# Two of 25 gather columns picked by ScalarE, with addresses made 32 at a time and attributes turned a chunk early

## The chip, the core and the metric

The kernel runs on one core of a Trainium2 chip. The metric is the device time of one execution in microseconds; less is better. Times of the kernel before are three runs and one execution under the profiler.

## What is computed

The reference is a graph network with two layers over 12,500 nodes of 96 features and 400,000 edges of 32 attributes; edges are sorted by their target `dst`.

```python
def _egnn_conv(x, src, dst, edge_attr, W_msg, W_edge, W_root, b):
    msg = x[src] @ W_msg + edge_attr @ W_edge
    agg = jax.ops.segment_max(msg, dst, num_segments=x.shape[0])
    agg = jnp.where(jnp.isneginf(agg), 0.0, agg)
    return agg + x @ W_root + b
h = jnp.maximum(_layernorm(x, axis=-1), 0.0)
c1 = leaky_relu(_egnn_conv(h,  src, dst, edge_attr, W1_msg, W1_edge, W1_root, b1))
c2 = leaky_relu(_egnn_conv(c1, src, dst, edge_attr, W2_msg, W2_edge, W2_root, b2))
return x + c2
```

## The kernel before

Everything is fp32. A node pass makes `feat_t`, the features with nodes along the columns (97 x 12,500, in SBUF, the last row ones for the bias), and writes `msg_table[layer]`, the product of the features with `W_msg`, to HBM. Then an edge pass makes the message of every edge and its running maximum, and a second node pass collects the maxima. This happens once per layer: norm pass, edge pass 0, mid pass, edge pass 1, final pass.

**The edge pass.** Partition p holds the edges 3125p to 3125p + 3124. They go in 125 chunks of T = 25 columns, so a chunk is 25 x 128 edges. Three slots (RING) hold the tiles of three chunks; the loop body is three chunks, with 41 iterations of it in all (the first written out) and a rest of two chunks. In a chunk

- **SP** (SyncE's queue) loads `ids` (the chunk's `src`), `picks` (the `src` of the last column, on one partition, in `ids_loads`) and `attr`, and stores `run`;
- **POOL** gathers 24 (TG) columns: each is one indirect DMA that brings 128 rows of `msg_table` into `rows` (line 386). Before a chunk it waits until the messages of the chunk three back are made;
- **ScalarE** makes the 25th column in another way: `pick` reads 32 edge sources from `picks` into 32 registers (`act.load`, line 702, a TENSOR_LOAD), and then for each of the 32 makes the address from the register (line 704, one register instruction) and copies one column of `feat_t`, 96 x 1, into `pick_t` (line 705). A chunk has four such batches: two stand before the copy of `pen` (line 721) and of the turned attributes (lines 724 to 727), two behind them;
- **TensorE** turns the chunk's attributes by seven transposes into the PSUM banks `turn_a` and `turn_b` (line 520), in layer 0 counts a histogram (`histogram`, line 507), waits for ScalarE's copies into `attr_t` and for the gathers, and then makes the messages in seven groups of up to four columns (QUADS): attributes by `w_blocks` (line 540), plus the gathered rows by the identity (line 543). In the last group it waits for `picked`, and multiplies `pick_t` by `w_msgs` (line 548);
- **VectorE** takes the running maximum over the 25 columns, one instruction each (line 958); in layer 0 it also makes the one-hot tiles of the histogram (lines 935, 938).

Each engine's order is the order of the code; semaphores alone couple them. `wait_slot` is a wait that is left out where its count is not positive; `apart` is one more semaphore instruction that only carries waits (lines 82 and 237 are theirs). ScalarE's order in a chunk before is: 64 picks, `pen`, wait for `turned`, three attribute copies, 64 picks.

Of the kernel before, what the change touches and what calls it, by code (L numbers as in the profile page):

```python
# [17 lines left out]


# [1 line left out]

# [1 line left out]

# [10 lines left out]
P = 128  # L34
N, D = 12500, 96
E, DE = 400000, 32
# [21 lines left out]
T = 25  # L58
RING = 3
CHUNKS = EPP // T  # L60
FULL, LEFT = divmod(CHUNKS, RING)
LAST = LEFT - 1
PICKED = 1
TG = T - PICKED
BATCH = 32
QUADS = [(4 * g, min(4, T - 4 * g)) for g in range((T + 3) // 4)]
NQ = len(QUADS)
# [28 lines left out]
def build(nc, x, src, dst, edge_attr, w_msg, w_edge, w_root, bias, out):  # L96
    with ExitStack() as ctx:  # L97
# [29 lines left out]
        ident = sb("ident", [P, P])  # L127
# [7 lines left out]
        penalty = sb("penalty", [P, EPP])  # L135
# [300 lines left out]
        def _(pe):  # L436
# [72 lines left out]
                mm.then_inc(hist_done, 1)  # L509

            def edge_pass(ph, layer):
                def step(i, slots=RING, last=False):
                    for c in range(slots):
                        k = RING * i + c

                        pe.wait_ge(ph.attr_loaded[c], 16 * (i + 1))
                        wait_slot(pe, ph.copied, 3 * k)
                        for g, (t, n) in enumerate(QUADS):
                            into = turn_a if g < 4 else turn_b
                            tr = pe.transpose(into[0:n * DE, (g % 4) * P:(g % 4 + 1) * P],  # L520
                                              attr[:, c, t * DE:(t + n) * DE], ident[:, :])
                            if g in (3, NQ - 1):
                                tr.then_inc(ph.turned, 1)
                        if layer == 0 and not (last and c == LAST):
                            histogram(k)

# [4 lines left out]
                        for g, (t, n) in enumerate(QUADS):  # L531
# [9 lines left out]
                                      start=True, stop=False)  # L541
                            if rest:
                                mm = pe.matmul(to[:, 0:rest * D], ident[:, :], rows[:, c, t * D:(t + rest) * D],  # L543
                                               start=False, stop=True)
                            for u in range(max(t, TG), t + n):
                                if u == TG:
                                    pe.wait_ge(ph.picked, k + 1)
                                mm = pe.matmul(to[:, (u - t) * D:(u - t + 1) * D],  # L548
                                               pick_t[:, c, (u - TG) * P:(u - TG + 1) * P], w_msgs[layer][:, :],
                                               start=False, stop=True)  # L550
                            mm.then_inc(ph.msg_ready, 1)

                step(0)
                with pe.Fori(1, FULL) as i:
                    step(i)
# [39 lines left out]
        def _(act):  # L595
# [98 lines left out]
                with act.Fori(1, NSTEPS) as it:  # L694
                    step(it)

            ids_of = [act.alloc_register(f"pick{n}") for n in range(BATCH)]

            def pick(ph, c, first, last):

                for at in range(first, last, BATCH):
                    act.load(ids_of, picks[0:1, c, at:at + BATCH])
                    for n in range(BATCH):
                        node = act.snap(ids_of[n], min_val=0, max_val=N - 1)
                        ins = act.copy(pick_t[:, c, at + n:at + n + 1], feat_t[0:D, bass.ds(node, 1)])  # L705
                return ins

            def edge_pass(ph, turned, setup=None):
                def step(i, slots=RING):
                    for c in range(slots):  # L710
                        k = RING * i + c

                        wait_slot(act, ph.msg_ready, NQ * (k - RING + 1))
                        act.wait_ge(ph.picks_loaded[c], 16 * (i + 1))
                        apart(act)
                        pick(ph, c, 0, PICKED * P // 2)
                        if setup is not None and isinstance(k, int) and k == 0:
                            setup()

                        wait_slot(act, ph.columns, T * (k - RING + 1))  # L720
                        act.copy(pen[:, c, :], penalty[:, bass.ds(T * k, T)]).then_inc(ph.pen_ready, 1)

                        act.wait_ge(ph.turned, 2 * k + 1)
                        act.copy(attr_t[:, c, 0:4 * P], turn_a[:, 0:4 * P]).then_inc(ph.copied, 1)  # L724
                        act.wait_ge(ph.turned, 2 * k + 2)
                        act.copy(attr_t[:, c, 4 * P:(NQ - 1) * P], turn_b[:, 0:(NQ - 5) * P]).then_inc(ph.copied, 1)
                        act.copy(attr_t[0:DE, c, (NQ - 1) * P:NQ * P], turn_b[0:DE, (NQ - 5) * P:(NQ - 4) * P]
                                 ).then_inc(ph.copied, 1)
                        pick(ph, c, PICKED * P // 2, PICKED * P).then_inc(ph.picked, 1)

                act.wait_ge(turned, NT * NG)
                step(0)
                with act.Fori(1, FULL) as i:
                    step(i)
                step(FULL, LEFT)

            norm_pass()

# [292 lines left out]
```

## Time and profile before

| | |
|---|---|
| median of 3 runs | 7896.71 us (7891.11 to 7897.71) |
| profiled execution | 7905.36 us, span of the core 7903.6 us |
| PE, PEld busy | 3542.4 us, 2268.6 us |
| VectorE busy | 2892.3 us |
| ScalarE busy | 3685.2 us |
| POOL busy | 5913.8 us |
| granted TensorE clock, mean | 0.67 |

Busy time counts each engine's instructions as a union, so overlapping copies count once. Register instructions and TENSOR_LOAD are not in it; they are read with a view of their source line, where they stand as ACTq (ScalarE's sequencer) or DVEq (VectorE's). "issue" as a releaser is time in which an engine waited for nothing that the profile shows.

### The profile page before, as it was taken

The numbers are of one execution on the slowest core, as the hardware profiler recorded it, in microseconds if no ns is written. First come the engines' busy times: TensorE is split into PE (matmuls) and PEld (weight loads), VectorE is DVE, ScalarE is ACT, GpSimd is POOL, SyncE is SP. The second block draws the span as 40 slices with busy tenths as digits, with TensorE's granted clock in tenths as the row PEclk, the third lists the DMA queues.
The fourth block names the chain that finished last, engine by engine and source line by source line (L and its number), as shares of the span: only waits on it lengthen the run. The fifth ranks groups of instructions, "written<-read, shape, count | busy, mean of one in ns | idle before, by whom it ended". The sixth has DMA issues, their size and how long they took to land. (4 is left out here: it accounts for less than half of the span.)

```text
span 7903.6 us, 123956 instructions
## 1 busy us (share of the span) xinstructions
PE 3542.4 (45%) x12882; PEld 2268.6 (29%) x12882; DVE 2892.3 (37%) x7095; ACT 3685.2 (47%) x33142; POOL 5913.8 (75%) x6254
## 2 busy tenths in 40 slices
PE   5454444544445444444644344343433434343343
PEld 4333333333333333333532222222222222222223
DVE  5544444444444444444322222222222222222222
ACT  4444444444444444444344444444444444444441
POOL 6777777777777777777777777777777777777776
PEclk9666666666666666666666666666666666666665
DMA  3333333333333333333323333333333333333333
GB/s 106 96 99 92 97 93 97 96 94 98 93 97 92 97 99 93 97 92 97 85 81 97 92 98 92 96 92 97 99 92 96 92 97 96 93 98 92 96 90 103
DMA packets 359316, 750.36 MB, mean 95 GB/s; under 512 B 182440, under 2 KB 195196, under 8 KB 326716
## 3 DMA queue, kind: packets, MB, share of 16 engines
q0 software_dynamic: 198528, 305.34, 17.6%
q1 hardware_dynamic: 150448, 422.60, 15.3%
q10 hardware_dynamic: 9612, 16.35, 0.7%
q14 instruction: 714, 5.85, 0.2%
q8 instruction: 14, 0.23, 0.0%
HBM read 422.02 MB, written 321.80 MB: 94 GB/s over the span
## 5 line engine op out<-in xcount | busy, mean ns | idle before, releaser
L386 POOL DMA_INDIRECT rows<-msg_table,ids x6000 | 5686.0, 948 | 1855.4 <-issue 1842.0
L705 ACT COPY pick_t<-feat_t 96x1 f32 x32000 | 3310.9, 191 | 2171.5 <-issue 2171.5
L958 DVE SCALAR_TENSOR_TENSOR run<-run,pen,bank 128x96 f32<-128x96 f32 x6250 | 1968.2, 315 | 4737.7 <-PE bank L543 4383.5
L540 PE MATMUL bank<-w_blocks,attr_t 128*128 128x384 f32 (+1 forms) x3500 | 1691.8, 571 | 3305.0 <-DMA rows<-msg_table,ids 3223.3
L540 PEld LDWEIGHTS bank<-w_blocks,attr_t 128*128 128x128 f32 (+1 forms) x3500 | 768.9, 234 | 3950.3 <-issue 3522.6
L543 PE MATMUL bank<-rows,ident 128*128 128x384 f32 x3000 | 1457.9, 573 | 0.0
L724 ACT COPY attr_t<-turn_a 128x512 f32<-128x512 f32 x250 | 146.5, 586 | 1724.6 <-PE turn_a L520 1724.6
L543 PEld LDWEIGHTS bank<-rows,ident 128*128 128x128 f32 x3000 | 695.7, 232 | 556.6 <-issue 286.2
L507 PE MATMUL spare_bank<-hot 128*125 128x100 bf16 x3125 | 362.8, 308 | 885.2 <-DVE hot L938 885.2
L507 PEld LDWEIGHTS spare_bank<-hot 128*125 128x125 bf16 x3125 | 342.6, 228 | 921.1 <-DVE hot L938 920.7
L935 DVE TENSOR_TENSOR hot<-iota_bank,node_p 128x3125 bf16<-128x3125 f32 x125 | 426.6, 3413 | 10.4 <-issue 10.3
L938 DVE TENSOR_TENSOR hot<-iota_bank,node_j 128x2500 bf16<-128x2500 f32 x125 | 344.0, 2752 | 0.0
L418 POOL DMA_INDIRECT node_in<-run_rows,end_ids x200 | 193.5, 968 | 65.9 <-issue 54.3
L520 PE MATMUL turn_a<-ident,attr 128*128 128x128 f32 x1000 | 151.6, 273 | 1.1 <-ACT msg_out L648 0.7
L473 PE MATMUL bank<-w_root,feat_t 97*125 97x96 f32 x400 | 100.3, 436 | 78.4 <-DVE node_in L837 78.4
L520 PE MATMUL turn_b<-ident,attr 128*128 128x128 f32 x750 | 123.4, 274 | 0.0
L520 PEld LDWEIGHTS turn_a<-ident,attr 128*128 128x128 f32 x1000 | 118.8, 148 | 1.6 <-ACT msg_out L648 0.9
L473 PEld LDWEIGHTS bank<-w_root,feat_t 97*125 97x125 f32 x400 | 95.2, 325 | 82.8 <-DVE node_in L837 82.7
L548 PE MATMUL bank<-w_msg,pick_t 96*128 96x96 f32 x500 | 115.4, 312 | 0.0
L462 PE MATMUL bank<-w_msg,feat_t 96*125 96x96 f32 x400 | 98.8, 433 | 1.4 <-ACT feat_t L638 1.4
L837 DVE TENSOR_TENSOR node_in<-node_in,bank 125x480 f32<-125x480 f32 x40 | 26.2, 654 | 199.1 <-DMA node_in<-run_rows,end_ids 199.1
L462 PEld LDWEIGHTS bank<-w_msg,feat_t 96*125 96x125 f32 x400 | 95.6, 326 | 2.6 <-issue 2.1
(96 smaller groups left out, 751.2 us busy)
## 6 DMA issues: line engine op xcount, KB each, us to landing
run_rows<-run SPq DMA_DIRECT2D x248, 1200.0 KB, 4.5
attr<-in_edge_attr SPq DMA_DIRECT2D x250, 400.0 KB, 3.3
rows<-msg_table,ids POOLq DMA_INDIRECT x6000, 2.5
msg_table<-msg_out ACTq DMA_DIRECT2D x40, 234.4 KB
out<-msg_out ACTq DMA_DIRECT2D x20, 234.4 KB
rows<-in_x SPq DMA_DIRECT2D x20, 210.0 KB
msg_out<-in_x SPq DMA_DIRECT2D x20, 210.0 KB
ids<-in_src SPq DMA_DIRECT2D x250, 12.5 KB, 1.7
```

What stands on the lines that cost most here:

```text
L386: pool.indirect_dma_start(out=rows[:, c, t * D:(t + 1) * D], out_offset=None, in_=table, in_offset=bass.IndirectOffsetOnAxis(ap=ids[:, c, ...
L418: pool.indirect_dma_start(out=node_in[:, b, j * D:(j + 1) * D], out_offset=None, in_=run_rows, in_offset=bass.IndirectOffsetOnAxis(ap=end_ ...
L462: mm = pe.matmul(bank[b % 2][0:NP, j * D:(j + 1) * D], feat_by_tile[0:D, GT * q + j, :], w_msgs[layer][:, :], start=True, stop=True)
L473: mm = pe.matmul(to[0:NP, j * D:(j + 1) * D], feat_by_tile[:, GT * q + j, :], w_roots[layer][:, :], start=True, stop=True)
L507: mm = pe.matmul(spare_bank[0:NP, 0:NODES], hot_p[:, t, :], hot_j[:, t, :], start=(t == 0), stop=(t == T - 1))
L520: tr = pe.transpose(into[0:n * DE, (g % 4) * P:(g % 4 + 1) * P], attr[:, c, t * DE:(t + n) * DE], ident[:, :])
L540: pe.matmul(to, attr_t[0:n * DE, c, g * P:(g + 1) * P], w_blocks[layer][0:n * DE, 0:n * D], start=True, stop=False)
L543: mm = pe.matmul(to[:, 0:rest * D], ident[:, :], rows[:, c, t * D:(t + rest) * D], start=False, stop=True)
L705: ins = act.copy(pick_t[:, c, at + n:at + n + 1], feat_t[0:D, bass.ds(node, 1)])
L935: dve.tensor_tensor(hot_p, iota_bank[:, 0:NP].unsqueeze(1).to_broadcast([P, T, NP]), node_p[:, bass.ds(T * k, T)].unsqueeze(2).to_broadcas ...
L938: dve.tensor_tensor(hot_j, iota_bank[:, 0:NODES].unsqueeze(1).to_broadcast([P, T, NODES]), node_j[:, bass.ds(T * k, T)].unsqueeze(2).to_br ...
L958: dve.scalar_tensor_tensor(out=run[:, c, t * D:(t + 1) * D], in0=was, scalar=pen[:, c, t:t + 1], in1=bank[BANK_OF[g]][:, s * D:(s + 1) * D ...
```

## The change

Three edits. PICKED goes from 1 to 2: ScalarE picks the last two columns of a chunk, so POOL gathers 23; `picks` and `pick_t` are twice as wide, and TensorE's sixth group has one picked column among its four. In `pick`, the 32 addresses of a batch are made first, and the 32 copies follow. And a chunk's attributes are turned by TensorE, and copied out by ScalarE, at the chunk before: ScalarE's order in a chunk is now `pen`, 256 picks without a break, the attribute copies of the next chunk. The wait for `consts_made` in layer 0 (`setup`) now stands ahead of the first chunk.

```diff
-PICKED = 1
+PICKED = 2
 TG = T - PICKED
...
+                def turn_attr(i, c):
+                    k = RING * i + c
+                    pe.wait_ge(ph.attr_loaded[c], 16 * (i + 1))
+                    wait_slot(pe, ph.copied, 3 * k)
...
                 def step(i, slots=RING, last=False):
                     for c in range(slots):
                         k = RING * i + c
-                        pe.wait_ge(ph.attr_loaded[c], 16 * (i + 1))
-                        wait_slot(pe, ph.copied, 3 * k)
...
+                        if not (last and c == LAST):
+                            turn_attr(*((i, c + 1) if c + 1 < RING else (i + 1, 0)))
                         if layer == 0 and not (last and c == LAST):
                             histogram(k)
...
+                turn_attr(0, 0)
                 step(0)
...
                 for at in range(first, last, BATCH):
+                    batch = next(batches)
+                    ids_of = [act.alloc_register(f"pick{batch}_{n}") for n in range(BATCH)]
                     act.load(ids_of, picks[0:1, c, at:at + BATCH])
-                    for n in range(BATCH):
-                        node = act.snap(ids_of[n], min_val=0, max_val=N - 1)
-                        ins = act.copy(pick_t[:, c, at + n:at + n + 1], feat_t[0:D, bass.ds(node, 1)])
+                    nodes = [act.snap(r, donate=True, min_val=0, max_val=N - 1) for r in ids_of]
+                    picked = [feat_t[0:D, bass.ds(node, 1)] for node in nodes]
+                    for column in picked:
+                        act.lower_ap(column)
+                    for n, column in enumerate(picked):
+                        ins = act.copy(pick_t[:, c, at + n:at + n + 1], column)
...
+                def attr_out(k, c):
+                    wait_slot(act, ph.msg_ready, NQ * (k - RING + 1))
+                    act.wait_ge(ph.turned, 2 * k + 1)
+                    act.copy(attr_t[:, c, 0:4 * P], turn_a[:, 0:4 * P]).then_inc(ph.copied, 1)
...
+                        wait_slot(act, ph.columns, T * (k - RING + 1))
+                        act.copy(pen[:, c, :], penalty[:, bass.ds(T * k, T)]).then_inc(ph.pen_ready, 1)
+
                         wait_slot(act, ph.msg_ready, NQ * (k - RING + 1))
                         act.wait_ge(ph.picks_loaded[c], 16 * (i + 1))
                         apart(act)
-                        pick(ph, c, 0, PICKED * P // 2)
...
-                        pick(ph, c, PICKED * P // 2, PICKED * P).then_inc(ph.picked, 1)
+                        pick(ph, c, 0, PICKED * P).then_inc(ph.picked, 1)
+                        if not (last and c == LAST):
+                            attr_out(k + 1, (c + 1) % RING)
```

**The order on ScalarE, in a batch of picks.** The engine is ScalarE (ACT), in the first chunk of layer 0; a row "ISA" at line 704 or 716 is the register instruction that makes addresses. Before:

```order
L702 TENSOR_LOAD picks
L704 ISA
L705 COPY pick_t<-feat_t 96x1
L704 ISA
L705 COPY pick_t<-feat_t 96x1
L704 ISA
L705 COPY pick_t<-feat_t 96x1
L704 ISA
```

and so on until 32 copies are made. With the change:

```order
L712 TENSOR_LOAD picks
L716 ISA x11
L718 COPY pick_t<-feat_t 96x1 x32
L712 TENSOR_LOAD picks
L716 ISA x11
L718 COPY pick_t<-feat_t 96x1 x32
```

A batch had 32 register instructions, one ahead of each copy; it has eleven, which make three addresses each (the last one two), all ahead of the first copy.

**The order on ScalarE, between two chunks.** The rows start at the last batch of the first chunk of layer 0 and end in the first batch of the second. With the change:

```order
L712 TENSOR_LOAD picks
L716 ISA x11
L718 COPY pick_t<-feat_t 96x1 x32
L726 COPY attr_t<-turn_a 128x512
L728 COPY attr_t<-turn_b 128x256
L729 COPY attr_t<-turn_b 32x128
L737 COPY pen<-penalty 128x25
L712 TENSOR_LOAD picks
L716 ISA x11
L718 COPY pick_t<-feat_t 96x1 x32
```

Before, the copies of `pen` and `attr_t` stood between the second and the third batch of their own chunk; there are now eight batches from one such place to the next, and the attribute copies are those of the chunk to come.

**The order on TensorE, at the end of one chunk and the start of the next.** With the change, in layer 0:

```order
L547 MATMUL bank<-w_blocks,attr_t 128x384
L550 MATMUL bank<-rows,ident 128x288
L555 MATMUL bank<-w_msg,pick_t 128x96
L547 MATMUL bank<-w_blocks,attr_t 128x96
L555 MATMUL bank<-w_msg,pick_t 128x96
L521 MATMUL turn_a<-ident,attr 128x128 x4
L521 MATMUL turn_b<-ident,attr 128x128 x2
L521 MATMUL turn_b<-ident,attr 32x128
L509 MATMUL spare_bank<-hot 125x100 x25
```

The sixth group takes three columns from the gathered rows and one from the picks, the seventh one from the picks; the transposes behind them (L521) are of the chunk after the one whose histogram and messages follow.

## Rows read from the trace of the kernel before

**Rows 1.** The page's groups: line engine op names xcount | busy, mean ns | idle before, releaser.
```profile
L386 POOL DMA_INDIRECT rows<-msg_table,ids x6000 | 5686.0, 948 | 1855.4 <-issue 1842.0
L705 ACT COPY pick_t<-feat_t 96x1 f32 x32000 | 3310.9, 191 | 2171.5 <-issue 2171.5
L958 DVE SCALAR_TENSOR_TENSOR run<-run,pen,bank 128x96 f32<-128x96 f32 x6250 | 1968.2, 315 | 4737.7 <-PE bank L543 4383.5
L540 PE MATMUL bank<-w_blocks,attr_t 128*128 128x384 f32 (+1 forms) x3500 | 1691.8, 571 | 3305.0 <-DMA rows<-msg_table,ids 3223.3
L724 ACT COPY attr_t<-turn_a 128x512 f32<-128x512 f32 x250 | 146.5, 586 | 1724.6 <-PE turn_a L520 1724.6
```

**Rows 2.** Timeline, POOL, in a chunk of layer 0: start us, length us, xcount [idle before].
```profile
2004.96 0.94 POOL L386 DMA_INDIRECT rows<-msg_table,ids  x1 [0.30 <-issue]
2006.21 0.94 POOL L386 DMA_INDIRECT rows<-msg_table,ids  x1 [0.30 <-issue]
2007.46 0.95 POOL L386 DMA_INDIRECT rows<-msg_table,ids  x1 [0.31 <-issue]
```

**Rows 3.** Timeline, ScalarE, the same stretch.
```profile
2004.86 3.27 ACT L705 COPY pick_t<-feat_t 96x1 f32 x32 [1.90 <-issue]
2010.21 0.39 ACT L705 COPY pick_t<-feat_t 96x1 f32 x3 [2.09 <-issue]
2010.79 2.96 ACT L705 COPY pick_t<-feat_t 96x1 f32 x29 [0.19 <-issue]
2015.64 3.27 ACT L705 COPY pick_t<-feat_t 96x1 f32 x32 [1.89 <-issue]
2027.09 0.59 ACT L724 COPY attr_t<-turn_a 128x512 f32<-128x512 f32 x1 [7.96 <-PE turn_a L520]
```

**Rows 4.** ScalarE's register instructions by source line: duration ns min/median/max, first and last start.
```profile
L702 ACTq TENSOR_LOAD <-picks x1000: 1938/1961/3443, 93.6 to 7740.6; - x167
L704 ACTq FUSED_REGOPS  x32000: 44/44/56, 95.8 to 7745.6; - x199
L721 ACTq FUSED_REGOPS  x240: 57/66/71, 186.7 to 7667.6; - x120
L723 ACTq FUSED_REGOPS  x240: 42/43/43, 186.8 to 7667.7; - x120
```

**Rows 5.** Timeline, ScalarE, last but one chunk of layer 0: picks, then `pen`.
```profile
3789.67 0.69 ACT L705 COPY pick_t<-feat_t 96x1 f32 x6
3790.26 0.21 ACT L721 COPY pen<-penalty 128x25 f32<-128x25 f32 x1
```

**Rows 6.** Timeline, ScalarE, first chunk of layer 1.
```profile
4008.33 0.21 ACT L721 COPY pen<-penalty 128x25 f32<-128x25 f32 x1
4008.44 0.57 ACT L724 COPY attr_t<-turn_a 128x512 f32<-128x512 f32 x1
4008.92 0.37 ACT L726 COPY attr_t<-turn_b 128x256 f32<-128x256 f32 x1
4009.18 0.25 ACT L727 COPY attr_t<-turn_b 32x128 f32<-32x128 f32 x1
```

**Rows 7.** Source lines 702 and 704 in 4008 to 4010 us.
```profile
L702 ACTq TENSOR_LOAD <-picks x1: 1961/1961/1961, 4008.3 to 4008.3; - x1
L704 ACTq FUSED_REGOPS  x2: 44/44/44, 4008.0 to 4008.1; - x2
```

**Rows 8.** VectorE in the norm pass: the loop's register instruction (L818), and what started after it.
```profile
L818 DVEq ALU_OP  x1: 40/40/40, 28.1 to 28.1; - x1
L801 DVE TENSOR_SCALAR node_in<-rows,moments,rstd x2: 325/326/327, 28.0 to 28.2; 125x96 f32<-125x96 f32 x2
L782 DVE BATCH_NORM_AGGREGATE moments<-stats x5: 148/149/175, 28.5 to 28.7; 125x2 f32<-125x6 f32 x5
```

**Rows 9.** Source lines 705 and 543 by layer, and 724: first and last start.
```profile
L705 ACT COPY pick_t<-feat_t x16000: 187/191/194, 95.9 to 3837.8; 96x1 f32 x198
L543 PE MATMUL bank<-rows,ident x1500: 486/486/847, 125.5 to 3847.6; 128*128 128x384 f32 x188
...
L705 ACT COPY pick_t<-feat_t x16000: 187/191/193, 3999.7 to 7745.7; 96x1 f32 x198
L543 PE MATMUL bank<-rows,ident x1500: 486/486/847, 4033.2 to 7754.4; 128*128 128x384 f32 x188
...
L724 ACT COPY attr_t<-turn_a x250: 572/586/587, 113.6 to 7734.8; 128x512 f32<-128x512 f32 x125
```

More of the change, by code:

```diff
@@ L20 @@
 from contextlib import ExitStack
+import itertools
 import numpy as np
@@ L511, in edge_pass @@
             def edge_pass(ph, layer):
+                def turn_attr(i, c):
+                    k = RING * i + c
+                    pe.wait_ge(ph.attr_loaded[c], 16 * (i + 1))
+                    wait_slot(pe, ph.copied, 3 * k)
+                    for g, (t, n) in enumerate(QUADS):
+                        into = turn_a if g < 4 else turn_b
+                        tr = pe.transpose(into[0:n * DE, (g % 4) * P:(g % 4 + 1) * P],
+                                          attr[:, c, t * DE:(t + n) * DE], ident[:, :])
+                        if g in (3, NQ - 1):
+                            tr.then_inc(ph.turned, 1)
                 def step(i, slots=RING, last=False):
@@ L514, in step @@
                         k = RING * i + c
-                        pe.wait_ge(ph.attr_loaded[c], 16 * (i + 1))
-                        wait_slot(pe, ph.copied, 3 * k)
[L518 to L523, printed above, removed]
+                        if not (last and c == LAST):
+                            turn_attr(*((i, c + 1) if c + 1 < RING else (i + 1, 0)))
                         if layer == 0 and not (last and c == LAST):
@@ L543, in step @@
                                 mm = pe.matmul(to[:, 0:rest * D], ident[:, :], rows[:, c, t * D:(t + rest) * D],
-                                               start=False, stop=True)
+                                               start=False, stop=(t + n <= TG))
                             for u in range(max(t, TG), t + n):
@@ L549, in step @@
                                                pick_t[:, c, (u - TG) * P:(u - TG + 1) * P], w_msgs[layer][:, :],
-                                               start=False, stop=True)
+                                               start=False, stop=(u == t + n - 1))
                             mm.then_inc(ph.msg_ready, 1)
+                turn_attr(0, 0)
                 step(0)
@@ L715, in step @@
                         apart(act)
-                        pick(ph, c, 0, PICKED * P // 2)
[L717 to L728, printed above, removed]
-                        pick(ph, c, PICKED * P // 2, PICKED * P).then_inc(ph.picked, 1)
+                        pick(ph, c, 0, PICKED * P).then_inc(ph.picked, 1)
+                        if not (last and c == LAST):
+                            attr_out(k + 1, (c + 1) % RING)
                 act.wait_ge(turned, NT * NG)
+                if setup is not None:
+                    setup()
+                attr_out(0, 0)
                 step(0)
@@ L734, in edge_pass @@
                     step(i)
-                step(FULL, LEFT)
+                step(FULL, LEFT, last=True)
             norm_pass()
```

8 lines of the change are left out of this document (6 added, 2 removed).

## The prediction

> **What bounds the kernel now.** I read the page's groups first, then the timeline of one chunk, then ScalarE's register instructions line by line, because the page leaves those out of busy time.
>
> In the groups [rows 1] the largest is POOL's 6000 gathers: 5686.0 us busy and 1842.0 us of "issue", time in which it waits for nothing. Together that is 7528 us of a span of 7903.6 us. The timeline shows the same in small [rows 2]: a gather every 1.25 us, with 0.30 us between two of them and no releaser. So a chunk lasts 24 x 1.25 = 30.0 us, and 250 chunks make the two edge passes. VectorE's groups wait for TensorE's bank, TensorE's for the gathers to land [rows 1]: both follow POOL. ScalarE is idle 7.96 us of a chunk, until TensorE has turned the attributes [rows 3]; over the run that is 1724.6 us [rows 1], some 6.9 us a chunk. That idle time is all the room that ScalarE has before it becomes the bound itself.
>
> **What the change takes from POOL.** One gather of 24: 250 x 1.25 = 313 us, if nothing else ends later. POOL's chunk becomes 23 x 1.25 = 28.8 us.
>
> **What it gives to ScalarE.** Eight batches of 32 picks a chunk in place of four. A batch now is, from its first copy to the next batch's first copy, about 5.2 to 5.45 us: 2010.21 - 2004.86 = 5.35 us with a semaphore instruction in it, 2015.64 - 2010.21 = 5.43 us with a pause of 0.19 us in it [rows 3]. Four make some 21 us, and with `pen` and the attributes that fits into 30 us. Eight at this price would be 42 us. So the question is only how much cheaper the new order makes a batch; to leave POOL the bound, it must come to 28.8 / 8 = 3.6 us or less.
>
> The terms of a batch in the new order:
>
> - *The load.* TENSOR_LOAD takes 1961 ns in the middle of 1000, never under 1938 [rows 4]. It is untouched, and there are eight: 15.7 us a chunk. From the last copy's start of one batch to the first copy of the next there are 1.90 + 0.19 = 2.09 us [rows 3]; less load (1.96) and one address instruction (0.04 [rows 4]), 0.09 us are handing over. Together 2.05 us.
> - *The addresses.* Each of eleven instructions holds three pairs of multiply and add in place of one. L723 has one pair and takes 43 ns, L721 has two and takes 66 [rows 4], so three are about 89 ns. To that comes the step from one instruction to the next. A pair of address and copy follows every (3.27 - 0.19) / 31 = 0.099 us [rows 3], of which the address takes 0.044: the step of both is 0.055. In layer 1 one address instruction, five copies handed over and the start of a load lie within about 0.2 us [rows 6, 7], so a copy costs this sequencer at most some 0.03 us and the address keeps 0.025 to 0.055; I take 0.036. Eleven times 0.125 us is 1.38 us. Before, an address was hidden: the next one was made while a copy ran. Now nothing runs beside the first ten. Bounds: 0.92 us if three pairs cost what one does (0.044 + 0.04), 1.58 us with 0.055 a step.
> - *The copies.* Does a copy follow faster when no address stands before it? Here the trace has a place: where `pen` is copied straight after a pick. The six picks end at 3789.67 + 0.69 = 3790.36, so the last began 0.19 us before, at 3790.17, and `pen` began at 3790.26 [rows 5]: 0.09 to 0.10 us, the pitch that there is with addresses. Layer 1 shows the same with work waiting behind it, `pen` at 4008.33 and the 512-column copy at 4008.44 [rows 6], 0.11 us for 25 columns. So the engine itself, not the address, sets the pitch: 0.097 us. Taking the addresses out of the way gains 2 ns a copy, and their own 1.38 us is then paid in the open.
> - *What lies beside the next load.* Copies that are handed over but have not started run beside the load that follows. At 4008.3 a load began while three copies were waiting, and it still took 1961 ns [rows 6, 7]. For a larger number the nearest row is VectorE's: its loop instruction ran at 28.1 us, after the body's last five aggregates had been handed over, which began at 28.5 us, with a tensor_scalar of 28.2 us waiting too [rows 8]. So six wait at least, and nothing there shows the queue full; I take seven. Then 24 pitches of the 32 copies lie on the path: 24 x 0.097 = 2.33 us.
>
> The Trainium skill ("Advanced Engine Details and Errata", Engine Queue Depths) gives ScalarE a queue of 8; by it one more copy lies beside the load, 0.097 x 8 x 250 = 194 us off my sum. The trace has only the floor of six.
>
> A batch is 2.05 + 1.38 + 2.33 = 5.76 us, longer than now. Eight are 46.1 us. `pen`, the attribute copies and their transposes cost little more: the copies run beside the next chunk's first load, as in layer 1 above, and TensorE has turned the attributes a chunk ahead, so the 6.9 us wait goes. What stays is ScalarE's seven register and wait instructions a chunk at about 0.08 us (0.044 and a step): 0.55 us. Pauses like the 0.19 us within a batch [rows 3], two or three a chunk, I count at nothing: seven waiting copies cover them. At 0.28 us each (the pause and the pitch it breaks), uncovered, they would add up to 0.8 us. **A chunk is 46.6 us on ScalarE**, against 28.8 us on POOL, which then waits for the messages of the chunk three back.
>
> The other edits add nothing there. TensorE gets one 96-column product a chunk and issues the transposes earlier; VectorE's 25 steps of 0.315 us [rows 1] fit many times. SP's load of `picks` has twice the elements, but is issued about three chunks ahead.
>
> **The sum.** ScalarE's first chunk starts when the first attributes are out, about 1 us after 113.6 us [rows 9]: 114.6. Between the layers the last pick was at 3837.8 and the first of layer 1 at 3999.7 [rows 9], 161.9 us; of these 9.8 (to the last message product from gathered rows, 3847.6) were a wait for late gathers, which will be long there, and about 1 less is the start of the next layer: 151. After the last pick 157.9 us remain to 7903.6, less 8.7 for the same reason (7754.4 - 7745.7 [rows 9]): 149. That is 415 us, and 250 x 46.6 = 11,650: a span of 12,065 us. The profiled execution is 1.8 us over its span, and 8.7 us (0.11%) over the median of the three runs; 12,067 less 0.11% gives the forecast, **12,054 us**, 53% slower.
>
> **Rivals.**
>
> *The copies come faster once nothing stands between them.* From the bank, two copies are 0.48 us apart at 512 columns and 0.26 at 256 [rows 6], 0.04 us fixed. If a one-column pick came at 0.04, a batch would be 2.05 + 1.38 + 0.96 = 4.39 us, a chunk 35.7, the run 9,330 us. Against it: `pen` behind a pick took 0.09 to 0.10 with no address between [rows 5], and a pick reads SBUF, not a bank.
>
> The Trainium skill ("ScalarE: Activation LUTs", What ACT_TABLE_LOAD costs) says that back-to-back ACTIVATEs overlap by about 93 ns; with 191 ns a copy, a pitch of 98, which would add 24 x 8 x 250 x 0.001 = 48 us to my sum.
>
> *Nothing runs beside the load.* If a load starts only when the copies have run, 31 pitches count: 2.05 + 1.38 + 3.01 = 6.44, a chunk 52.1, the run 13,430 us. The three waiting copies of layer 1 speak against it.
>
> *POOL stays the bound.* Then the gather's price is gained: 7896.7 - 313 = about 7,585 us. The place is ScalarE's batch, and the point is 3.6 us. After load and hand-over 1.55 us remain for 32 copies and eleven addresses, which is 5 ns a copy with the addresses at 1.38. It takes copies and addresses that hide almost wholly behind one another and the load. The rows show an in-order sequencer whose load holds up all that comes behind it, so I see little for it.
>
> That the change does not do what it says is out: the order shows eight loads a chunk and the addresses ahead.
>
> **How the numbers follow.** My forecast has 0.88; faster copies 0.06, no overlap 0.03, POOL as the bound 0.03 (0.02 faster by more than 0.2%, 0.01 within 0.2%, about what a measurement here can tell from no change). Ends of the forecast: each copy more or less in the queue is 194 us; addresses at 0.92 us give 920 us less, at 1.58 us 400 more; uncovered pauses up to 200 more. Cheap addresses with seven waiting give 11,130; six waiting, dear addresses and some pauses 12,700. The range is 11,100 to 12,700; the rivals lie outside it.
>
> **What would show it.** Right: 64,000 picks, in groups of 32 of about 3.2 us with about 3.3 us of idle time ahead of each (load 1.96, addresses 1.4); 2000 loads of still 1.96 us; ScalarE idle for no engine; VectorE waiting for TensorE, TensorE for `pick_t`; POOL's gathers with long gaps, some 18 us a chunk; the attribute copies without a wait for `turn_a`. Wrong: picks with a pitch near 0.04 us, loads much under 1.9 us, or POOL at a gather every 1.25 us throughout.

## The result, and the profile after

| | before | after |
|---|---|---|
| median of 4 runs | 7895.9 us (7891.11 to 7897.71) | 11,306.01 us (11,294.39 to 11,310.81) |
| ratio | | 1.4318, 95% interval [1.4293, 1.4343] |
| span of the profiled execution | 7903.6 us | 11,292.6 us |
| ScalarE busy, POOL busy | 3685.2, 5913.8 us | 6466.2, 5662.9 us |
| granted TensorE clock, mean | 0.67 | 0.62 |

The change makes the kernel 43% slower; 12,054 us were forecast. The page's groups answer to [rows 1]:

```profile
L718 ACT COPY pick_t<-feat_t 96x1 f32 x64000 | 6128.8, 187 | 4407.8 <-issue 4354.0
L388 POOL DMA_INDIRECT rows<-msg_table,ids x5750 | 5436.4, 945 | 5306.6 <-PE bank L555 3538.1
L976 DVE SCALAR_TENSOR_TENSOR run<-run,pen,bank 128x96 f32<-128x96 f32 x6250 | 1968.1, 315 | 8123.6 <-PE bank L555 6724.5
L555 PE MATMUL bank<-w_msg,pick_t 96*128 96x96 f32 x1000 | 370.4, 474 | 6688.8 <-ACT pick_t L718 6688.8
...
L726 ACT COPY attr_t<-turn_a 128x512 f32<-128x512 f32 x250 | 143.4, 574 | 40.8 <-PE turn_a L521 40.8
```

Read from the bottom: the wait for turned attributes, 1724.6 us before, is 40.8 us; TensorE waits 6688.8 us for ScalarE's picks, VectorE for TensorE, and POOL, which had no releaser before, for TensorE too, 3538.1 us. ScalarE alone waits for almost nothing that the page shows: 4354.0 of the 4407.8 us ahead of its picks are "issue". Where that lies the timeline tells, ScalarE over the end of one chunk and the start of the next (the rows that answer to [rows 3]):

```profile
2005.96 3.06 ACT L718 COPY pick_t<-feat_t 96x1 f32 x32 [2.28 <-issue]
2011.04 3.06 ACT L718 COPY pick_t<-feat_t 96x1 f32 x32 [2.01 <-issue]
2016.10 3.06 ACT L718 COPY pick_t<-feat_t 96x1 f32 x32 [2.00 <-issue]
...
2029.48 0.57 ACT L726 COPY attr_t<-turn_a 128x512 f32<-128x512 f32 x1
2029.96 0.36 ACT L728 COPY attr_t<-turn_b 128x256 f32<-128x256 f32 x1
2030.22 0.25 ACT L729 COPY attr_t<-turn_b 32x128 f32<-32x128 f32 x1
2030.38 0.21 ACT L737 COPY pen<-penalty 128x25 f32 x1
2032.14 3.06 ACT L718 COPY pick_t<-feat_t 96x1 f32 x32 [1.56 <-issue]
2039.13 1.02 ACT L718 COPY pick_t<-feat_t 96x1 f32 x10 [3.92 <-issue]
```

and ScalarE's register instructions by source line (duration min/median/max in ns, first and last start), which answer to [rows 4]: all loads of layer 0, and then the one load of 2011 to 2015 us and the address instructions of 2031 to 2033 us.

```profile
L712 ACTq TENSOR_LOAD <-picks x1000: 1931/1963/3984, 115.7 to 5548.9; - x167
...
L712 ACTq TENSOR_LOAD <-picks x1: 1944/1944/1944, 2013.0 to 2013.0; - x1
...
L716 ACTq FUSED_REGOPS  x11: 61/74/79, 2031.0 to 2032.0; - x11
```

One batch can be put together from these. Copies come every (3.06 - 0.19) / 31 = 0.0925 us. The batch that starts at 2011.04 has its next load at 2013.0, 21 pitches later: 22 copies have begun, **ten still wait when the load begins**, and they run beside it. It is the usual case: in the whole trace ten wait at 1750 of the 1999 loads that follow a batch. The load lasts 1.944 us; then eleven address instructions follow one another at 0.10 us (ten steps from 2031.0 to 2032.0), 1.11 us, and the next batch starts at 2016.10. So a batch is about 2.0 (copies ahead of the load) + 1.97 (load and handing over) + 1.11 (addresses) = 5.08 us. The mean of a chunk is (5548.9 - 115.7) / 999 x 8 = 43.5 us; eight batches of 5.08 are 40.6 of it.

The other 2.9 us: sorted by start, the second load of a chunk averages 3.14 us in the trace (3.92 us of idle time at 2039.13) and the first 2.07, against 1.95 to 1.97 for the other six, 1.3 us a chunk together. The remainder, about 1.6 us, was not measured piece by piece: in it lie the changeover between chunks, pauses of 0.27 us (the 2.28 among gaps of 2.01) and short waits for VectorE and TensorE.

### The profile page after: what moved, and what is told of

The parts are those of the page before. It is cut to its first block, busy times and chain, and to the rows that moved or that the text cites. A ratio compares the mean times of both kernels' runs of the same rounds, so it can differ in the third digit from the quotient of the medians.

```text
span 11292.6 us, 147632 instructions
## 1 busy us (share of the span) xinstructions
PE 3698.8 (33%) x13382; PEld 2536.6 (22%) x13382; DVE 2892.3 (26%) x7095; ACT 6466.2 (57%) x65142; POOL 5662.9 (50%) x6004
## 4 chain that ended last, share of the span: by engine, by line
ACT 55%; issue 25%; ACTq 17%; PE 1%; POOL 1%; DMA 1%; DVE 1%; POOLq 0%; DVEq 0%; SPq 0%
ACT pick_t L718 52%; ACTq L716 14%; ACTq L712 3%; ACT attr_t L726 1%; POOL node_in L420 1%; DMA node_in<-run_rows,end_ids 1%; ACT attr_t L728 1%; PE bank L464 0%; ACT attr_t L729 0%; ACT pen L737 0%; PE bank L555 0%; DVE run L976 0%; DVE node_in L858 0%; DVE node_in L855 0%; PE spare_bank L450 0%
## 5 line engine op out<-in xcount | busy, mean ns | idle before, releaser
L718 ACT COPY pick_t<-feat_t 96x1 f32 x64000 | 6128.8, 187 | 4407.8 <-issue 4354.0
L388 POOL DMA_INDIRECT rows<-msg_table,ids x5750 | 5436.4, 945 | 5306.6 <-PE bank L555 3538.1
L555 PE MATMUL bank<-w_msg,pick_t 96*128 96x96 f32 x1000 | 370.4, 474 | 6688.8 <-ACT pick_t L718 6688.8
L555 PEld LDWEIGHTS bank<-w_msg,pick_t 96*128 96x128 f32 x1000 | 250.0, 310 | 6845.4 <-ACT pick_t L718 6802.8
L547 PE MATMUL bank<-w_blocks,attr_t 128*128 128x384 f32 (+1 forms) x3500 | 1622.5, 552 | 52.7 <-DMA rows<-msg_table,ids 30.8
L550 PE MATMUL bank<-rows,ident 128*128 128x384 f32 (+1 forms) x3000 | 1285.7, 513 | 0.0
L521 PE MATMUL turn_a<-ident,attr 128*128 128x128 f32 x1000 | 265.1, 421 | 2.5 <-ACT attr_t L729 1.4
L521 PEld LDWEIGHTS turn_a<-ident,attr 128*128 128x128 f32 x1000 | 216.5, 243 | 3.9 <-issue 2.3
L521 PE MATMUL turn_b<-ident,attr 128*128 128x128 f32 x750 | 211.7, 421 | 0.0
L726 ACT COPY attr_t<-turn_a 128x512 f32<-128x512 f32 x250 | 143.4, 574 | 40.8 <-PE turn_a L521 40.8
L521 PEld LDWEIGHTS turn_b<-ident,attr 128*128 128x128 f32 x750 | 143.9, 203 | 0.0
## 6 DMA issues: line engine op xcount, KB each, us to landing
ids<-in_src SPq DMA_DIRECT2D x250, 12.5 KB, 5.0
```

What stands on the lines that cost most here:

```text
L388: pool.indirect_dma_start(out=rows[:, c, t * D:(t + 1) * D], out_offset=None, in_=table, in_offset=bass.IndirectOffsetOnAxis(ap=ids[:, c, ...
L547: pe.matmul(to, attr_t[0:n * DE, c, g * P:(g + 1) * P], w_blocks[layer][0:n * DE, 0:n * D], start=True, stop=False)
L555: mm = pe.matmul(to[:, (u - t) * D:(u - t + 1) * D], pick_t[:, c, (u - TG) * P:(u - TG + 1) * P], w_msgs[layer][:, :], start=False, stop=( ...
L718: ins = act.copy(pick_t[:, c, at + n:at + n + 1], column)
```

## The experiments

The theory: ScalarE's sequencer works in order, and what a batch costs is the load, the addresses that no copy covers, and the copies that are not still waiting when the next load begins. Rivals: the load is not what counts, or the hoisted addresses are the whole loss. All runs but the last two are the changed kernel with one thing altered; times are medians, and ratios are to the kernel before on the same chip.

**One address ahead of each copy again.**

```diff
-                    nodes = [act.snap(r, donate=True, min_val=0, max_val=N - 1) for r in ids_of]
...
-                    for n, column in enumerate(picked):
-                        ins = act.copy(pick_t[:, c, at + n:at + n + 1], column)
+                    for n in range(BATCH):
+                        node = act.snap(ids_of[n], donate=True, min_val=0, max_val=N - 1)
+                        ins = act.copy(pick_t[:, c, at + n:at + n + 1], feat_t[0:D, bass.ds(node, 1)])
```

> Theory: a chunk is ScalarE's own serial chain, load + addresses + the copies that do not lie beside the next load. With one address ahead of each copy again (two columns picked, attributes early as in the change), the pitch goes back to 0.099 us and nothing lies beside the load: a batch is 2.05 + 31 x 0.099 + 0.1 = 5.2 us against 5.08 measured in the change, so a chunk is about 1 to 1.5 us longer and the run 11,550 to 11,750 us. Rival (the prediction's working, by which addresses in a block cost more than they give): the run is 1,000 us shorter than the change's, near 10,300 us.

11,304.62 us (11,300.05 to 11,305.3), ratio 1.4323 [1.4299, 1.4347]: the same as the change, outside the range that I had given and far from the rival. Its address instruction by source line, and its timeline on ScalarE:

```profile
L715 ACTq FUSED_REGOPS  x64000: 37/37/43, 118.0 to 11149.0; - x200
```

```profile
2006.67 3.06 ACT L715 COPY pick_t<-feat_t 96x1 f32 x32 [1.87 <-issue]
2011.60 2.14 ACT L715 COPY pick_t<-feat_t 96x1 f32 x22 [1.87 <-issue]
2013.90 1.02 ACT L715 COPY pick_t<-feat_t 96x1 f32 x10 [0.16 <-issue]
```

Each address is hidden behind a copy, at the same pitch of 0.0925 us; but the sequencer gets no lead: over the trace at most one copy waits when a load begins, and 1.87 us of idle time stand at the load. An estimate says why. In the change one address instruction follows another after 0.10 us and lasts 74 ns, 26 ns besides, and handing over a copy takes some 25 ns (batches of 8, below); 37 + 26 + 25 = 88 ns for an address and a copy is hardly less than the engine's 92.5. A batch is 2011.60 - 2006.67 = 4.93 us, and its pauses (0.16) are no longer covered. Hoisting pays 1.11 us of open addresses for ten copies beside the load (0.93 us) and covered pauses: nothing is left. The address here takes 37 ns (44 in the kernel before [rows 4], where the register was not given up to it, `donate`), and the pitch is 0.0925 us in place of 0.099.

**One column.**

```diff
-PICKED = 2
+PICKED = 1
```

> One column picked (POOL gathers 24), addresses in a block and attributes early as in the change. Theory: POOL is the bound again at 24 x 1.25 = 30.0 us a chunk, ScalarE needs 4 x 5.08 + 2.5 = 23 us and waits; the run is within 0.3% of the kernel before, 7,880 to 7,910 us, and the copies of the attributes no longer wait for TensorE. Rival: the early turning or the block of addresses itself costs on the path (a wait of TensorE or SP that the two columns hide): over 8,000 us.

7893.57 us (7889.57 to 7897.33), ratio 1.0 [0.9991, 1.001]. That is as expected: POOL is the bound again, and the second and third edits are worth nothing under it. One detail of the expectation fails: turned early or not, the attributes are still waited for, 1481.8 us of ScalarE's idle time, because TensorE itself follows POOL. The groups of this run:

```profile
L388 POOL DMA_INDIRECT rows<-msg_table,ids x6000 | 5675.9, 946 | 1854.1 <-issue 1840.5 <-DMA msg_table<-msg_out 13.5
...
L726 ACT COPY attr_t<-turn_a 128x512 f32<-128x512 f32 x250 | 146.5, 586 | 1481.8 <-PE turn_a L521 1481.8
```

**Half the load and half the addresses.** 16 registers for 32 copies, each address used twice.

```diff
-                    ids_of = [act.alloc_register(f"pick{batch}_{n}") for n in range(BATCH)]
-                    act.load(ids_of, picks[0:1, c, at:at + BATCH])
+                    ids_of = [act.alloc_register(f"pick{batch}_{n}") for n in range(BATCH // 2)]
+                    act.load(ids_of, picks[0:1, c, at:at + BATCH // 2])
...
-                    picked = [feat_t[0:D, bass.ds(node, 1)] for node in nodes]
+                    picked = [feat_t[0:D, bass.ds(node, 1)] for node in nodes for _ in range(2)]
```

> Each batch loads 16 registers and makes 16 addresses; every address serves two copies (so half the picked rows are those of another edge). Theory with a load in proportion to its registers (61 ns each): load 0.99 in place of 1.96 us, six address instructions in place of eleven (0.50 us less): a batch 5.08 - 0.97 - 0.50 = 3.6 us, a chunk about 32 us, the run 8,350 to 8,600 us. Rival, a load that costs the same whatever it loads: only the addresses are saved, 8 x 0.5 = 4 us a chunk, 10,300 us. Rival, the copies alone are the bound (ScalarE busy to the brim): no change, 11,300 us.

8203.81 us, ratio 1.0394 [1.0373, 1.0415]: the same copies in 3,100 us less, and 1.8% under the expected range. Both rivals, 10,300 and 11,300 us, are out. The batch came as reckoned (3.61 us, below). What stands beside the eight batches in a chunk was less than I had put in: a chunk is 31.1 us (first loads of neighbouring chunks in layer 0), 2.2 us over eight batches, where I had allowed some 3.

**Batches of 8.**

```diff
-BATCH = 32
+BATCH = 8
```

> Batches of 8 in place of 32, all else as in the change. Theory with a load in proportion and ten copies that may wait beside a load: all eight copies lie beside the next load; a batch is 0.49 + 0.03 + three address instructions 0.30 + handing over eight copies 0.12 = 0.94 us, 32 of them 30.1 us, a chunk 32 to 33.5 us, the run 8,400 to 8,800 us. Rival, a load with a large fixed part (0.5 us or more): at least 16 us a chunk more than that, over 12,000 us. Rival, no copy lies beside a load: 8 x 0.093 = 0.74 us more a batch, 24 us a chunk, over 14,000 us.

9904.25 us, ratio 1.2549 [1.2524, 1.2574]: 13% above the top of my range, and far under both rivals (12,000 and 14,000 us). Its loads, and its timeline on ScalarE:

```profile
L712 ACTq TENSOR_LOAD <-picks x8000: 534/544/2011, 116.0 to 9749.9; - x196
```

```profile
2019.90 0.84 ACT L718 COPY pick_t<-feat_t 96x1 f32 x8 [0.21 <-issue]
2020.95 0.84 ACT L718 COPY pick_t<-feat_t 96x1 f32 x8 [0.21 <-issue]
```

and the loads of 16 registers in the run before it:

```profile
L712 ACTq TENSOR_LOAD <-picks x2000: 1004/1022/3602, 115.6 to 8045.5; - x182
```

Loads of 8, 16 and 32 registers take 544, 1022 and 1963 ns: (1963 - 544) / 24 = 59 ns a register and some 70 ns beside them. The load is a price per pick, not per batch. A batch of 8 is 1.05 us: load 0.544, three addresses 0.30, and so 0.21 for handing over eight copies, some 0.025 us each; I had reckoned a batch of 0.94. That is 3.5 us of a chunk; 32 such batches are 33.6 us of the 37.9 that a chunk took, and the other 4.3, where I had allowed 2 to 3.4, hold 1.6 of slow loads. Here the sequencer is the bound throughout and the copies (8 x 0.0925 = 0.74 us) hide behind it; in batches of 32 the copies are handed over faster than they run, and the load begins only when ten are left. By the first run's terms a batch of half loads is 2.0 + 1.02 + 0.61 = 3.63 us; the timeline of that run has 2005.25 - 2001.64:

```profile
2001.64 3.07 ACT L718 COPY pick_t<-feat_t 96x1 f32 x32 [0.55 <-issue]
2005.25 3.06 ACT L718 COPY pick_t<-feat_t 96x1 f32 x32 [0.55 <-issue]
```

**One address instruction ahead of every three copies.**

```diff
-                    for column in picked:
-                        act.lower_ap(column)
-                    for n, column in enumerate(picked):
-                        ins = act.copy(pick_t[:, c, at + n:at + n + 1], column)
+                    for three in range(0, BATCH, 3):
+                        for column in picked[three:three + 3]:
+                            act.lower_ap(column)
+                        for n in range(three, min(three + 3, BATCH)):
+                            ins = act.copy(pick_t[:, c, at + n:at + n + 1], picked[n])
```

> The change, with one thing moved: the address instructions, which each make three addresses, stand one ahead of every three copies in place of eleven ahead of all 32. My theory: the queue between ScalarE's sequencer and the engine holds about ten copies, so that a load can begin when copy 22 of 32 starts; what the sequencer does between the load and the copies is then one address instruction (0.10 us) and not eleven (1.11 us). A batch takes 0.10 + 22 x 0.0925 + 1.97 = 4.1 us in place of 5.08, a chunk 8 x 4.1 + 0.54 + 0.56 of pauses + 1.2 of slow second loads = 35.1 us, the kernel 415 + 250 x 35.1 = 9,190 us (9,000 to 9,400). Rival: a copy is handed over only when its address is made and the address instruction waits for the engine, so that hiding addresses eats the lead (as with one address ahead of each copy, which changed nothing): 11,300 us.

9428.98 us (9427.71 to 9447.19), ratio 1.1944 [1.1926, 1.1963], 0.3% above the expected range; the rival, 11,300 us, is out. The timeline on ScalarE:

```profile
2036.27 3.06 ACT L719 COPY pick_t<-feat_t 96x1 f32 x32 [3.51 <-issue]
2040.36 3.06 ACT L719 COPY pick_t<-feat_t 96x1 f32 x32 [1.02 <-issue]
2044.45 3.06 ACT L719 COPY pick_t<-feat_t 96x1 f32 x32 [1.03 <-issue]
```

A batch is 4.09 us, as expected: 74 ns for three addresses is cheap enough to hide behind copies and let the sequencer run ten copies ahead. The second load of a chunk grew to 3.58 us on average (3.14 in the change), 0.4 of the 1.0 us by which the chunk of 36.1 us is longer than reckoned. So the gain of the second edit was in three addresses per instruction, and its loss in standing all eleven ahead of the first copy.

**Attributes in their own chunk.** `turn_attr` and `attr_out` stand in the chunk itself again, as before the change; ScalarE's part of it:

```diff
-                        pick(ph, c, 0, PICKED * P).then_inc(ph.picked, 1)
-                        if not (last and c == LAST):
-                            attr_out(k + 1, (c + 1) % RING)
+                        pick(ph, c, 0, PICKED * P // 2)
...
+                        act.wait_ge(ph.turned, 2 * k + 1)
+                        act.copy(attr_t[:, c, 0:4 * P], turn_a[:, 0:4 * P]).then_inc(ph.copied, 1)
...
+                        pick(ph, c, PICKED * P // 2, PICKED * P).then_inc(ph.picked, 1)
```

> The change without its third edit: TensorE turns a chunk's attributes and ScalarE copies them out in that chunk itself, as before; two columns and addresses ahead stay. My theory: TensorE has a chunk's attributes turned long before ScalarE, which is the bound, comes to copy them, so the edit is worth nothing here: 11,250 to 11,450 us. Rival: TensorE stands behind ScalarE's picks and turns the attributes only when they are done, so that ScalarE waits for a turn in each chunk (2 to 3 us with the transposes and the copies): 11,800 to 12,050 us.

11,342.25 us (11,338.84 to 11,345.64), ratio 1.4367 [1.4345, 1.4389], 0.3% above the change, at the edge of the intervals, and in the expected range: the third edit is worth that much here at most. Among ScalarE's waits in this run none is for a turn of attributes, so the rival is out.

**The slow second load.** Three runs. First SyncE's store of a chunk's result is cut in two:

```diff
-                        edge_store(ph, i - 1, c)
+                        edge_store(ph, i - 1, c, 0, TAIL)
+                        edge_store(ph, i - 1, c, TAIL, T)
...
```

> The change, with SyncE's store of a chunk's result cut in two: 20 columns as soon as they are ready, the last five when the chunk ends. My theory of the slow second load (3.14 us on average against 1.97 elsewhere): it is the 1.2 MB store leaving SBUF beside it, not the load's place in the chunk. The slow loads then move to the later batches, in which the larger store now lies, and the second load of a chunk falls to 2.0 to 2.4 us; the time stays within 1% (11,200 to 11,400 us). Rival: the second load is slow by its place in the chunk (what VectorE, TensorE or the queue do there): it stays near 3.1 us and no other load is slow.

11,460.49 us, ratio 1.4516 [1.4494, 1.4539], 1.4% above the change and 0.5% above the expected range. It does not tell the theory from the rival: SyncE still came to both pieces at once, at the chunk's start, as its timeline shows, so the larger one didn't move. First and second loads average 2.85 and 3.0 us, so two loads of a chunk are slow now in place of one; that is 0.66 us more a chunk, some 165 us, about all by which the run is longer.

```profile
2016.28 1.11 SPq L296 DMA_DIRECT2D run_rows<-run  x2
```

Then the store is held back:

```diff
+                        sp.wait_ge(ph.columns, T * (RING * i + c - 1) + TAIL)
                         edge_store(ph, i - 1, c)
```

> The change, with SyncE's store of a chunk's result held back until VectorE has 20 columns of the chunk before the one being loaded, in the middle of ScalarE's chunk and not at its start; ids, picked numbers and attributes are still loaded at the start. (The cut store left the place as it was: both pieces were issued together at the chunk's start.) My theory: ScalarE's second load of a chunk is slow (3.14 us on average, 1.95 to 2.07 for the others) because the 1.2 MB store of SBUF lies beside it. Then a load in the middle of the chunk, the fourth to sixth, becomes slow, 2.5 to 3.6 us, and the second falls to 2.0 to 2.3; the time stays within 1% of the change (11,200 to 11,400 us). Rival: what makes it slow is one of the loads issued at the chunk's start (ids, picked numbers, attributes) or VectorE's and POOL's work that begins there: the second load stays at 2.8 to 3.3 us and no other is slow.

11,272.98 us (11,272.21 to 11,279.95), ratio 1.4282 [1.4258, 1.4305]. The second load is 1.97 us on average in both layers, as expected. In layer 1 the fourth is slow, 3.19 us; in layer 0 the fifth (2.58) and sixth (2.25). But SyncE stands still while it waits, so the loads of ids, numbers and attributes moved with the store. SyncE and ScalarE in layer 1 of this run:

```profile
6502.88 0.36 SPq L296 DMA_DIRECT2D run_rows<-run  x1
6503.78 0.34 SPq L282 DMA_DIRECT2D ids<-in_src  x1
6504.36 0.93 SPq L286 DMA_DIRECT2D picks<-in_src  x1
6505.61 1.56 SPq L292 DMA_DIRECT2D attr<-in_edge_attr  x1
```

```profile
6502.91 3.07 ACT L719 COPY pick_t<-feat_t 96x1 f32 x32 [2.00 <-issue]
6509.49 3.06 ACT L719 COPY pick_t<-feat_t 96x1 f32 x32 [3.51 <-issue]
6514.57 3.06 ACT L719 COPY pick_t<-feat_t 96x1 f32 x32 [2.02 <-issue]
```

The gap of 3.51 us ahead of 6509.49 is the slow load. The place in the chunk is out, and so is other engines' work at the chunk's start. Last, the attribute load is cut to one tile of 25, in every chunk after the first three (n is all 25 tiles for those):

```diff
-                sp.dma_start(attr[:, c, :], attr_chunks[:, RING * i + c, :])
+                sp.dma_start(attr[:, c, 0:n], attr_chunks[:, RING * i + c, 0:n])
...
-                        attr_loads(ph, i, c)
+                        attr_loads(ph, i, c, DE)
```

> The change, with the attribute load of every chunk after the first three cut from 400 KB to 16 KB (one tile of 25; this leaves out the attributes of the other tiles, which keep the values of the first three chunks). With the store held back, the slow load moved with all that SyncE issues, store and loads, so the two are still to be told apart. My theory: the 1.2 MB store of SBUF makes ScalarE's second load of a chunk slow; it stays at 2.8 to 3.3 us on average without the attributes, and the time within 0.5% of the change. Rival: the attributes' load into SBUF does: the second load falls to 2.0 to 2.2 us, and the time by some 290 us to 11,000.

One run, 11,315.4 us, against 7895.93 us before. The second load is 3.0 us on average in both layers, the first 2.3. So it isn't the bytes of the attributes. What remains is the 1.2 MB store, beside ids of 12.5 KB and numbers of 1 KB.

The DMA packets in the traces narrow it to the store. Packets of a chunk's store are of 9600 bytes, those of an attribute load of 3200. In the trace of the change 192 of the 2000 loads last over 1.2 times the median; store packets were under way during 191 of them, and the 1703 loads that met none average 1.96 us. The shorter loads of the batches of 8 part the two better: 158 loads met over 0.3 us of store packets and no other packet of SyncE's queue, and average 1.66 us; 274 met over 0.3 us of attribute packets and none of a store, and average 0.554 us, against 0.545 over all 7389 that met no store. No run leaves the stores out, and what in a store slows a register load is open.

**Versions that might beat both.** With three copies per address instruction a picked column is four batches of 4.09 us. The slots of the ring can differ:

```diff
-PICKED = 2
-TG = T - PICKED
+PICKED = [2, 2, 1]
+MOST = max(PICKED)
+TG = [T - n for n in PICKED]
-BATCH = 32
+BATCH = 16
```

(TG and PICKED are then read by slot, as TG[c].)

> A version that may beat both kernels: of three chunks two have two columns picked by ScalarE and one has one, one address instruction ahead of every three copies, and batches of 16 registers. My theory: a batch of 16 costs the sequencer a load of 1.02 us, six address instructions of 0.10 us, partly beside copies, and 16 handovers of 0.024 us, 2.0 us in all, so a chunk of two columns takes ScalarE 16 x 2.0 + 1.1 = 33 us and one of one column 17 us; the mean of 2, 2, 1 is 27.7 us, and POOL with 23, 23 and 24 gathers needs (27.55 + 27.55 + 28.8) / 3 = 27.97 us. POOL bounds it again: 7,896 - 208 = 7,690 us (7,660 to 7,800). Rival: three slots don't even out chunks of 33 and 17 us, or slow loads add 2 us a chunk: ScalarE bounds it at 30 us a chunk, 7,900 to 8,000 us.

8271.16 us, ratio 1.0478 [1.0463, 1.0492]: slower, and above both the expected range and the rival's. Two slips stand in the expectation. It gave POOL's chunks one gather too few (24 are 30.0 us, 23 are 28.8 [rows 2], so the mean is 29.2; the saving of 208 us is right), and it left slow loads and pauses out of ScalarE's. A batch of 16 was 2.02 us as reckoned, but a chunk of two columns took 36 us (from one copy of `pen` to the next), and ScalarE stays the bound at (8273.6 - 415) / 250 = 31.4 us a chunk, with 415 us outside the chunks as in the change. POOL waits 493.9 us for TensorE:

```profile
2026.96 0.21 ACT L739 COPY pen<-penalty 128x25 f32 x1
...
2062.96 0.21 ACT L739 COPY pen<-penalty 128x25 f32 x1
...
L389 POOL DMA_INDIRECT rows<-msg_table,ids x5832 | 5514.3, 946 | 2277.2 <-issue 1782.0 <-PE bank L556 493.9 <-DMA run_rows<-run 0.6
```

So the next version gives ScalarE less. Against the one above:

```diff
-PICKED = [2, 2, 1]
+PICKED = [2, 1, 1]
...
-BATCH = 16
+BATCH = 32
```

> A version that may beat both kernels: of three chunks one has two columns picked by ScalarE and two have one; batches of 32, one address instruction ahead of every three copies. My theory: a chunk of two columns takes ScalarE 36.1 us and one of one column about 18.6 us, 73.3 us for three, and POOL with 23, 24 and 24 gathers needs 27.55 + 28.8 + 28.8 = 85.2 us. POOL bounds it, with 1.25 us less for three chunks: 7,895 - 250 x 1.25 / 3 = 7,790 us (7,770 to 7,830). Rival: the ring of three chunks can't even out a chunk of 36 us that is longer than POOL's own, so POOL waits some 2 us in every third chunk: 7,890 to 8,000 us.

**7791.88 us** (7791.41 to 7792.8), ratio 0.987 [0.9853, 0.9886], in the expected range: 1.3% less than the kernel before, small but clear of the interval. The 103 us are the 84 gathers less (x5916) at 1.25 us, 105 us (the same slip of one gather stands in its expectation, and cancels in the difference). Its groups:

```profile
L389 POOL DMA_INDIRECT rows<-msg_table,ids x5916 | 5593.8, 946 | 1831.4 <-issue 1831.4
L720 ACT COPY pick_t<-feat_t 96x1 f32 x42752 | 4096.5, 187 | 1757.8 <-issue 1757.1
```

POOL has no releaser again, and the ring evens out chunks of two columns, some 35 us on ScalarE, that are longer than POOL's own.

## Why the prediction was right, and where its terms were off

**The bound moves to ScalarE's batch: right.** 3.6 us a batch was the point up to which POOL would have stayed the bound; 5.08 came. Half loads, at 3.61 us a batch and with the slow loads on top, are still 4% slower than before; one column in two of three slots is faster.

**A chunk of 46.6 us: too long by 3.1 us**, which over 250 chunks is the whole error. Outside the chunks 415 us remain (11,292.6 - 250 x 43.51), as reckoned. Per chunk:

| term | predicted | measured |
|---|---|---|
| addresses, 8 x 11 | 8 x 1.38 = 11.0 | 8 x 1.11 = 8.9 |
| copies ahead of the load | 8 x 2.33 = 18.6 | 8 x 2.0 = 16.0 |
| load and handing over | 8 x 2.05 = 16.4 | 8 x 1.97 = 15.8 |
| slow first and second loads | 0 | 1.3 |
| changeover, waits, pauses (measured: the remainder) | 0.55 | 1.6 |
| sum | 46.6 | 43.5 |

**That the time lies in the range is in part luck.** The first three terms were too long by 5.3 us, and the last two too short by 2.35. With the measured batches and the last two terms as predicted a chunk would have been 41.2 us and the run some 10,700 us, under the low end of the range of 11,100. The range let the queue differ by one copy from the seven chosen, though the rows had shown only that it holds six or more; it holds three more than chosen, by the prediction's own price 580 us.

**"Longer than now" was wrong.** The prediction made a batch 5.76 us, longer than the 5.2 to 5.45 that it read from the kernel before. It is 5.08 us, shorter. The second edit is no part of what made the kernel slower: with an address ahead of each copy the time is the same (11,304.62 us). The second column is, with eight batches in place of four: with one column the ratio is 1.0.

- *Addresses.* I extrapolated 89 ns for three pairs from instructions with one and two pairs [rows 4], and took a step of 0.036 us from a bound. They take 74 ns, and 0.10 us from one to the next. The lower bound given, 0.92 us, held.
- *Copies beside the load.* Seven were chosen, from a floor of six on VectorE; ten wait on ScalarE when the load begins, 21 pitches behind the first copy. The Trainium skill ("Advanced Engine Details and Errata", Engine Queue Depths) gives a queue of 8, nearer than my seven; the trace shows ten waiting, more than the page states, and the trace decides.
- *"The engine itself, not the address, sets the pitch: 0.097 us"* was half right. The engine's own pitch is 0.0925 us, with or without addresses between (one ahead of each copy, ahead of three, ahead of 32); the 0.099 of the kernel before goes with its 44 ns address, 7 ns more than the 37 with which one address ahead of each copy keeps 0.0925; no run changed that alone. The Trainium skill ("ScalarE: Activation LUTs", What ACT_TABLE_LOAD costs) says that back-to-back ACTIVATEs overlap by about 93 ns. Taken over to these copies of 187 ns that is an estimate of 94 ns, and the trace's 92.5 agrees.
- *Nothing late beside the loads* was wrong: no term stood for a load that is slowed by the store beside it, 1.3 us a chunk, 325 us in all. That took back a quarter of the 5.3 us by which the first three terms were too long.
- *Pauses at nothing, covered by waiting copies* held in part: a pause of 0.27 us still shows now and then in a gap. The term of changeover and waits, 0.55, came to 1.6.
- *The other edits add nothing*: shown, 0.3% at most for the attributes, and 1.0 as the ratio with one column.
- *What would show it*: most of it came. POOL's gaps are some 14 us a chunk (3538.1 / 250), not 18, and the second load of a chunk averages 3.14 us, not 1.96. The idle time ahead of a group is 2.0 us, not 3.3: that sentence added load and addresses and forgot the copies that lie beside the load, which the sum did not (it would give 2.6).

The rivals: "copies faster" is out by the pitch, "nothing beside the load" by the ten copies, "POOL stays the bound" by the 3538.1 us that POOL waits for TensorE.

## What to carry to other kernels

An engine's sequencer is a resource of its own: add up its loads, register instructions and handed-over copies, and compare that sum with the engine's pitch; the busy column shows none of it. Here merging register work paid only where it stayed spread among the copies (9,429 us against 11,306), a few addresses ahead of each group, so that waiting copies cover the next load. Where a shift of work by whole units overshoots, give the ring's slots different shares, as the version of 7791.88 us does.

## What the runs showed of the hardware that I had not expected

- A load of registers from SBUF costs per register: 544, 1022 and 1963 ns for 8, 16 and 32.
- A load of 32 registers, 1.96 us by itself, averages 3.14 us in second place of a chunk, where most meet packets of a 1.2 MB store from SBUF. It lasted up to 4.0 us in the change, and 5.5 in the run with the store held back, beside packets of two stores.
- One register instruction makes three addresses in 74 ns where one makes a single address in 37 ns.
- Ten one-column copies wait for ScalarE's engine while its sequencer is already in a load.
